# Attention's order of work: maximum scores of the next group spread over TensorE's iteration, K1 and V1 side by side

### What is the reference?

```python
# x: (1, 128, 128, 128) f32; HEADS = 8, HEAD_DIM = 32
h = layernorm(_ln_c(x)) * ln_gamma + ln_beta
Q, K, V = h @ Wq, h @ Wk, h @ Wv                  # (b, s, i, 8, 32)
G = sigmoid(h @ Wg + bg)
scores = einsum('bsihd,btihd->bihst', Q, K) / sqrt(32)
vals = G * einsum('bihst,btihd->bsihd', softmax(scores, -1), V)
x = x + vals @ Wo + bo                            # attention over s, for each column i
t = tokens of x                                   # 16384 x 128
n = _ln_t(t)
out = t + n + sum over the top 2 of 8 experts of weight_e * (gelu(n @ w1[e] + b1[e]) @ w2[e] + b2[e])
```

### Which lines change?

TensorE takes column 0 of the next group's maximum scores behind Q0, column 1 behind Q1 and column 2, as before, behind G1, where the first two stood behind the third exponential's and the third values' work. The scores and values of the group itself move too, V1 comes right behind K1, and the logits behind both. The orders of ScalarE and VectorE follow. The sync queue's program is not touched.

```diff
--- before.py
+++ after.py
@@ -32,7 +32,7 @@
 
 SLOTS, WAITING = 8, 12
 
-RING = ("XT", "G0", "V0", "Q0", "MT23", "K0", "O", "Q1", "TT", "K1", "LG", "V1", "G1", "MT01")
+RING = ("XT", "G0", "V0", "Q0", "MT23", "K0", "O", "Q1", "TT", "K1", "V1", "LG", "G1", "MT01")
 PAR = {"XT": 0, "G0": 1, "V0": 0, "Q0": 1, "MT23": 0, "K0": 1, "O": 0, "Q1": 1, "TT": 0, "K1": 0, "LG": 1, "V1": 1,
        "G1": 0, "MT01": 1}
 ACT_READS = ("XT", "G0", "V0", "Q0", "MT23", "K0", "Q1", "TT", "K1", "V1", "G1", "MT01")
@@ -621,9 +621,9 @@
 
                 if next2:
                     input_hi(g, count("XT"))
-                if 0 < g <= GROUPS:
-                    gates(g - 1, COLS - 1)
                 if next1:
+                    if g:
+                        act.wait_ge(denom_ready, COLS * g)
                     project_gate("G0", g + 1, count("G0"))
                 if here:
                     exponentials(g, 0)
@@ -631,21 +631,24 @@
                     project_v("V0", g + 1, count("V0"))
                 if next2:
                     project_qk("Q0", g, count("Q0"))
+                if 0 < g <= GROUPS:
+                    gates(g - 1, COLS - 1)
                 if here:
                     maxima("MT23", 1, count("MT23"))
-                    exponentials(g, 1)
                 if next2:
                     project_qk("K0", g, count("K0"))
                 if here:
+                    exponentials(g, 1)
                     gates(g, 0)
+                    exponentials(g, 2)
                 if next2:
                     project_qk("Q1", g, count("Q1"))
                 if 2 <= g < GROUPS + 2:
                     token_columns(g)
-                if here:
-                    exponentials(g, 2)
                 if next2:
                     project_qk("K1", g, count("K1"))
+                if next1:
+                    project_v("V1", g + 1, count("V1"))
                 if here:
                     gates(g, 1)
                 if batch_at(g, 3) is not None:
@@ -657,7 +660,6 @@
                 if 0 <= g - PAIRS_FROM_ITERATION < PAIR_DMAS:
                     load_pairs(w1_pairs, w1_map, *divmod(g - PAIRS_FROM_ITERATION, 2), w1_in)
                 if next1:
-                    project_v("V1", g + 1, count("V1"))
                     project_gate("G1", g + 1, count("G1"))
                     maxima("MT01", 0, count("MT01"))
                 if here:
@@ -986,7 +988,7 @@
                     input_lo(g, high("XT"))
                 if here:
                     column_max(g, COLS - 1)
-                if 0 < g <= GROUPS:
+                if g == GROUPS:
                     gate_values(g - 1, COLS - 1)
                 if put is not None:
                     place_in_class(put)
@@ -1000,11 +1002,10 @@
                     second_choice(counted_in)
                 if next2:
                     project_qk("Q0", g, high("Q0"))
-                if put is not None:
-                    place_tokens(put)
-                    advance(put)
-                if counted_in is not None:
-                    count_classes(counted_in)
+                if 0 < g < GROUPS:
+                    gate_values(g - 1, COLS - 1)
+                if next1:
+                    column_max(g + 1, 0)
                 if here:
                     denominators(g, 0)
                 if next3:
@@ -1013,36 +1014,38 @@
                     project_qk("K0", g, high("K0"))
                 if 0 < g < GROUPS:
                     residual(g - 1, count("O"))
-                if here:
-                    gate_values(g, 0)
-                if 0 < g < GROUPS:
                     n = token_stats(g - 1, dve_read.of(g, "O"))
                 if g < GROUPS:
                     aggregate(waiting(g - 1), 0 if next3 else COLS, 2 * COLS if g else COLS, n)
+                if next2:
+                    project_qk("Q1", g, high("Q1"))
+                if here:
+                    gate_values(g, 0)
+                if put is not None:
+                    place_tokens(put)
+                    advance(put)
+                if counted_in is not None:
+                    count_classes(counted_in)
                 if here:
                     denominators(g, 1)
                 if next2:
-                    project_qk("Q1", g, high("Q1"))
+                    project_qk("K1", g, high("K1"))
                 if next1:
-                    column_max(g + 1, 0)
-                if next2:
-                    project_qk("K1", g, high("K1"))
+                    column_max(g + 1, 1)
+                if given is not None:
+                    share_of_b(given)
+                if here:
+                    gate_values(g, 1)
                 if 2 <= g < GROUPS + 3:
                     logits_read(g)
                 if here:
-                    gate_values(g, 1)
-                if given is not None:
-                    share_of_b(given)
-                if next1:
-                    column_max(g + 1, 1)
-                if here:
                     denominators(g, 2)
+                if chosen is not None:
+                    first_choice(chosen)
                 if next1:
                     column_max(g + 1, 2)
                 if here:
                     gate_values(g, 2)
-                if chosen is not None:
-                    first_choice(chosen)
                 if g == 2:
                     split_second_bias()
 
@@ -1261,44 +1264,42 @@
                     pe.wait_ge(xn_ready, g + 3)
                     bank_free(g, "XT")
                     transpose_input(g)
+                feature("G0")
                 if here:
                     pe.wait_ge(max_done, COLS * g + COLS - 1)
                     scores_for_max(g, COLS - 1)
-                feature("G0")
-                if here:
                     attend_scores(0)
                 value("V0")
                 if next2:
                     pe.wait_ge(ring_dve, dve_read.of(g, "XT"))
                 feature("Q0")
-                if here:
-                    attend_values(0)
+                next_scores(0)
+                if here:
                     pe.wait_ge(max_done, COLS * (g + 1))
                     bank_free(g, "MT23")
                     transpose_maxima("MT23", 1)
                     attend_scores(1)
+                    attend_values(0)
                 feature("K0")
                 if 0 < g <= GROUPS:
                     pe.wait_ge(gated_ready, COLS * g)
                     bank_free(g, "O")
                     output_item(g - 1)
                 if here:
-                    attend_values(1)
+                    attend_scores(2)
                 feature("Q1")
+                next_scores(1)
                 if 2 <= g < GROUPS + 2:
                     tokens_item(g)
                 if here:
-                    attend_scores(2)
-                next_scores(0)
+                    attend_values(1)
                 feature("K1")
+                value("V1")
+                if here:
+                    attend_scores(3)
+                    attend_values(2)
                 if 2 <= g < GROUPS + 3:
                     logits_item(g)
-                if here:
-                    attend_values(2)
-                next_scores(1)
-                if here:
-                    attend_scores(3)
-                value("V1")
                 feature("G1")
                 next_scores(2)
                 if next1:
```

### What does the profiler show before the change?

How to read it: one execution, slowest core, us unless ns; L and a number is a source line. 1 busy time by engine, 2 the same in 40 slices (tenths; PEclk the granted TensorE clock), 3 DMA queues, 4 the chain that set the end, 5 groups by cost and what they waited for, 6 DMA issues and landing times.

```text
span 929.5 us, 25117 instructions
## 1 busy us (share of the span) xinstructions
PE 794.3 (85%) x8805; PEld 653.0 (70%) x8805; DVE 712.0 (77%) x1993; ACT 612.8 (66%) x1451; POOL 610.2 (66%) x697
## 2 busy tenths in 40 slices
PE   3799799999999999998989999898722999989984
PEld 2567677777777777777767777676511988988884
DVE  4678778897888888888898988988582766767673
ACT  2276566766677676676767766576421889888884
POOL 5426465447787677866768676677464777777775
PEclk9599899999999999999999999999755999999998
DMA  3364345445565545645445564444732333333330
GB/s 83 86 148 100 91 118 144 116 99 131 147 178 148 142 119 145 158 123 149 111 110 131 132 160 114 107 104 112 214 98 68 88 104 104 106 106 104 96 77 20
DMA packets 108266, 108.97 MB, mean 117 GB/s; under 512 B 15953, under 2 KB 75320, under 8 KB 108145
## 3 DMA queue, kind: packets, MB, share of 16 engines
q1 hardware_dynamic: 70657, 75.81, 33.0%
q0 software_dynamic: 9056, 17.14, 6.2%
q10 hardware_dynamic: 28432, 14.43, 5.6%
HBM read 27.15 MB, written 29.43 MB: 61 GB/s over the span
## 4 chain that ended last, share of the span: by engine, by line
PE 35%; DVE 25%; issue 10%; DMA 9%; ACT 7%; SPq 6%; POOL 6%; ACTq 0%; DVEq 0%; POOLq 0%
SPq L306 6%; POOL out_dram L517 4%; PE bank L1171 4%; PE bank L1163 4%; DMA out_dram<-result,rows_in 4%; PE bank L1156 4%; PE bank L1127 4%; PE bank L1219 3%; PE bank L1174 3%; DMA stack<-max_t 3%; DVE qk_parts L796 3%; PE bank L1129 3%; PE bank L1128 3%; PE bank L1188 3%; DVE row_max L801 2%
## 5 line engine op out<-in xcount | busy, mean ns | idle before, releaser
L517 POOL DMA_INDIRECT out_dram<-result,rows_in x155 | 153.5, 990 | 58.6 <-issue 39.3
L801 DVE TENSOR_REDUCE row_max<-bank 128x8 bf16<-128x1024 f32 x128 | 155.9, 1218 | 39.7 <-PE bank L1156 39.7
L446 POOL TENSOR_TENSOR rstd<-var_eps,pow_half 128x8 f32<-128x8 f32 (+1 forms) x36 | 55.0, 1528 | 197.9 <-DVE var_eps L772 171.9
L569 ACT ACTIVATE prob<-bank 128x1024 f32<-128x1024 f32 x128 | 131.2, 1025 | 62.9 <-PE bank L1163 62.1
L482 POOL DMA_INDIRECT placed<-payload,row_of x128 | 128.8, 1006 | 40.2 <-issue 35.8
L542 ACT ACTIVATE qk_parts<-bank 128x512 bf16<-128x512 f32 x128 | 76.5, 598 | 82.9 <-PE bank L1129 79.3
L796 DVE TENSOR_TENSOR qk_parts<-bank,qk_parts 128x512 bf16<-128x512 f32 x128 | 87.5, 684 | 40.0 <-ACT qk_parts L542 39.2
L698 ACT ACTIVATE act_h<-bank,pair_w 128x128 f32<-128x128 f32 x310 | 96.8, 363 | 16.3 <-PE bank L1377 15.7
L1127 PE MATMUL bank<-t_hi,w_hi 128*128 128x512 f32 x192 | 91.9, 479 | 16.9 <-DVE qk_parts L796 11.3
L1377 PE MATMUL bank<-in_t,pair_w 128*128 128x128 f32 x620 | 96.3, 279 | 0.2
L1388 PE MATMUL bank<-w_pairs,act_h 128*128 x620 | 95.3, 276 | 0.1
(11 more groups left out here) (155 smaller groups left out, 2055.9 us busy)
## 6 DMA issues: line engine op xcount, KB each, us to landing
stack<-qk_parts SPq DMA_DIRECT2D x384, 128.0 KB
placed<-blank ACTq DMA_DIRECT2D x31, 332.5 KB
rows_in<-placed SPq DMA_DIRECT2D x155, 66.5 KB
xres<-in_x_dram SPq DMA_DIRECT2D x32, 256.0 KB, 2.7
out_dram<-result,rows_in POOLq DMA_INDIRECT x155, 2.3
placed<-payload,row_of POOLq DMA_INDIRECT x128, 3.4
b_pairs<-blank SPq DMA_DIRECT2D x1, 1777.8 KB
stack<-max_t SPq DMA_DIRECT2D x64, 4.0 KB
```

The source lines that it names most:

```text
L517: nc.gpsimd.indirect_dma_start(out_rows, bass.IndirectOffsetOnAxis(ap=rows_in[:, t % RING_IN, NUMBER:ROW].bitcast(I32), axis=0), result[:, ...
L569: nc.scalar.activation(prob[:, c % 2], score_exp, ACT.Exp, scale=SCALE).then_inc(prob_ready, 1)
L801: nc.vector.tensor_reduce(row_max[:, c, :], score_max, AX_X, ALU.max).then_inc(max_done, 1)
```

### How fast was the old version?

| what | value |
|---|---|
| median of the runs | 935.45 us |
| the profiled execution, its own time | 931.26 us |
| its span in the trace | 929.5 us |
| TensorE busy over the span | 794.3 us, 85% |
| VectorE, ScalarE, GpSimd busy | 712.0, 612.8, 610.2 us |
| TensorE busy, 200 to 300 / 300 to 400 / 400 to 500 us | 93.09 / 93.63 / 92.16 us |
| granted TensorE clock in those stretches | 1.00 |
| experts, 740 to 930 us: TensorE busy | 163.88 us |
| column maxima L801 in 200 to 640 us | 88, four to an iteration |

### What was predicted before the run?

TensorE, 90 to 94% busy in attention's 32 iterations, was taken to set the pace. A 6.2 us wait, less 1.0 us of today's waits and a quicker build, gave 4.4 us times 30, 132 us on 935.45: 1067 us, range 1025 to 1105.

### Did it help?

Change in run time: +26.8%.

The changed kernel takes 1182.03 us (median of 4 runs, 1180.13 to 1186.05) against 937.01 us before (4 runs): 1.2678 times as long, 95% interval 1.2623 to 1.2733, or 245.0 us more. The forecast was 1067 us, with a range of 1025 to 1105.

A forecast was written before the change was run, and what follows sets the result against it.

The forecast's parts named there:

- Where the wait comes from: At column 0's scores behind Q0: TensorE asks before the next stack lands, some 6 us, and the delay repeats every iteration.
- The length of one stop: TensorE's wait for the next stack behind Q0, from 415.25 us to a landing put near 421.5: 6.2 us an iteration.
- The credit for today's waits: In each attention iteration, the 1.0 us of waits it has now is taken off the 6.2 us, leaving 5.2 us.
- the sum: Per attention iteration: 6.2 us wait, 5.2 without today's waits, 4.4 used; times 30 iterations, 132 us on 935.45.
- The discount for a quicker build: On the sync queue, ten stack issues took 7.88 us and could take 6.4: up to 1.5 us back, 4.4 us used.
- the gaps that the change closes: On TensorE, gaps ahead of the logits and V1 that the change closes, taken as inside the 4.4 us an iteration.
- The other side: Stack early in most iterations: only waits ahead of logits and projections shrink, near 915 us; faster by over 1%, chance 0.05.

### Why the direction was right and the size was wrong

**The cause.** The changed kernel is 245.0 us slower (1182.03 us, forecast 1067), in the main because TensorE now asks for the next group's stack right behind block Q0, before the DMAs that build it have landed. It stood idle there 30 times, 157.3 us in all, and worked at half its clock for a while behind each stop. The same new order with column 0 scored from a stack already there took 975.51 us, so this wait with what follows from it is worth 206.5 us. That single move made in the old kernel took 1146.46 us (one run), 211 us above the old kernel beside it. In both the wait for the stack went or came with the time.

**Where the wait comes from: right.** The prediction said that the new place of column 0's scores lies ahead of the landing, and that the delay would repeat in every iteration, as the next stack isn't started until this iteration's fourth exponential's scores and the next maxima are done. The trace has exactly this chain: maxima issued at 416.44 us, ten transfers of 0.60 us and up behind them, landing at 426.63, scores at 426.67. The Trainium skill, "DMA: Bandwidth & Descriptors", section "Rules for kernel authors", advises to issue a DMA early, compute, and wait on its semaphore late. This trace agrees: with the wait late, TensorE lost 9.4 us to maxima and nothing to the stack; with the wait early, 157.3 us.

**The length of one stop: 6.2 us forecast, 5.2 measured.** The 6.2 us were 10.3 us from the issue of the first maxima to the landing, less 4.1 us of TensorE's work up to the end of Q0. The first was about right: over 29 of the stops (the first, with twelve transfers in place of ten behind its maxima, left out) the landing came 10.1 us after the issue, 9.6 to 11.1. The second was too short: TensorE came to the wait 5.0 us after the issue on average. Where nothing held it up it took 4.1 us as before the change (issue 471.43, end of Q0 475.53) and stood for 5.63 us; in others it waited for VectorE on the way, as for 1.22 us at 419.43, and stood for 4.31. Only ahead of five of the 29 stops was its granted clock in this stretch under 1.00 (0.74 to 0.85), so slow work that hides in the stop explains the smaller part.

```profile
481.16 1.03 PE L1159 MATMUL bank<-stack 96*128 96x128 bf16 x8 [5.63 <-DMA stack<-qk_parts]
```

**The credit for today's waits: wrong.** The prediction took off "the 1.0 us of waits that an iteration has now". No row gave this figure: the waits of the old kernel from 200 to 650 us add up to 36.2 us, about 1.6 us an iteration. And they were not absorbed. The wait for the maxima fell from 9.4 to 2.9 us over the whole span (before: the first row below), the logits' for VectorE from 7.7 to nothing and the projections' for `t_lo` from 19.8 to 11.7, 22.3 us in all; but waits for `row_max` rose from 1.5 to 10.3 us, for the class counts from 11.8 to 19.8 and for the Q and K parts from 11.3 to 15.4, 20.9 us in all. TensorE's idle time rose by 155.8 us, which is the stack's wait with no credit at all. The errors on the length of the stop and on the credit cancel, so the 5.2 us that the sum had before its last discount were met, by luck.

```profile
PE bank L1163 <- DMA stack<-max_t: 9.4, 12, 1.2
PE bank L1127 <- DVE t_lo L790: 19.8, 9, 4.9
PE bank L1223 <- DVE row_count L904: 11.8, 2, 7.8
```

**The discount for a quicker build: wrong.** The sum went from 5.2 to 4.4 us an iteration, since ten issues took 7.88 us in the row used and could take 6.4. They did get quicker, 6.87 us on average over the 29 stops. But the same estimate had the stack landing 1.7 us behind the last issue's end, and it landed 2.5 us behind it (424.09 to 426.63 us). The two nearly cancel, and the discount of 0.8 us with the landing left where it was made the forecast 24 us too small.

**The step that failed most: the sum counted idle time alone.** "4.4 us times 30 iterations" prices the stop and assumes that the work around it keeps its speed. It doesn't. In the kernel before, TensorE's longest single wait between 200 and 650 us is 2.4 us, and its granted clock from 200 to 500 us is 1.00. In the changed one, right behind a stop of 4.8 us, the granted clock was 0.60 over 7.6 us, mostly at the lower level of 1.2 GHz, and the same matmuls took 99.0 us longer over the span. With the wait taken away from column 0 they took 79.2 us less (814.1 against 893.3 us); with 80 and with 112 matmuls that need nothing new put ahead of the wait, to fill the stop, the rest of the work took 58.0 and 81.0 us less. So the idle stretches at the stop cause some 80 of the 99 us. The Trainium skill, "TensorE: Matmul & The Clock Gate", section "HAM oscillation — how this bites in real kernels", describes a kernel in which the wait for each tile's DMA lets the clock fall, so that every next tile starts at half speed. This trace agrees, once an iteration: behind 29 of the 30 stops the eight scores took 1.03 us or more against 0.62, and behind the other one, at 101.02 us, the clock was down to 0.50 one microsecond later.

**The two parts don't simply add.** The fills gave back 58.0 and 81.0 us of busy time but only 30 us of the kernel's time each (1151.94 us in one run, and 1151.66), as the stop and its fill grew from 157.3 to 183.4 and 205.6 us. In the filled kernels the stack landed 10.6 and 10.5 us after the first maxima's issue, against 10.1, and the longer fill shoots past the landing in most iterations (only 7 waits are left). Both hide a part of the gain, so what the clock alone costs the kernel wasn't measured; 30 us is what either fill gained.

**The rest of the new order, some 40 us, wasn't foreseen.** The prediction took the new order's other moves for neutral or slightly good ("the gaps that the change closes"). With the wait taken away from column 0 the kernel is still 4.7% slower than before (3.8 to 5.5%); in its profiled execution TensorE idles 21.1 us more and its matmuls take 19.8 us longer. It waits 35.5 us for the maxima of columns 2 and 3, where the old one waited 9.4: their scores come earlier in TensorE's order, their transfer still stands behind the stack's ten in the sync queue. In the changed kernel itself this wait is only 2.9 us, and yet it takes 35.6 us more than the old kernel with the single move (one run): TensorE is 12.0 us longer idle and 27.6 us longer busy. One source shows in its trace and not in that of the single move: five times block G1 waits 2.2 to 2.3 us until VectorE has read K1 out of its bank, and with it the clock falls, here to 0.50 over the next 5 us, though TensorE works through them (stretch, length, busy, granted clock, DMA, GB/s):

```profile
385.98 0.79 PE L1130 MATMUL bank<-t_hi,w_hi 128*128 128x512 f32 x1 [2.27 <-DVE qk_parts L798]
```

```profile
386.00:391.00 5.00, 5.00 (x40) 0.50 0.68 183
```

How much of the 35.6 us this makes is not shown. An attempt to put the next maximum scores back late, with the rest of the new order kept, took 1053.39 us and settles nothing here: VectorE's maximum stood behind its work for placing tokens, and TensorE waited 65.0 us for it.

**The other side.** The chance for a faster kernel rested on the stack landing early in most iterations. Of the 31 times that TensorE asks for it, it was there once.

### What carries over to other kernels?

When a consumer moves forward in one engine's order, follow its producer back through the other queues, across the iteration's border, and compare the landing with the new place; here 10.2 us of issues and transfer stood against the work up to Q0, and no row of the old kernel's waits showed it, since the old order asked about 2 us after the landing on average. If the producer can't start before the same iteration's end, the difference is paid every time around. Then price the stop twice on TensorE: its idle time, and the same matmuls at the lower clock behind it; and let no existing wait be credited until the trace shows that the stop covers it.

### What did the hardware show that was not expected?

- Stops of about 5 us brought the clock down for a stretch longer than themselves: 4.84 us idle, then 7.6 us at a granted clock of 0.60 with TensorE 99% busy in it (7.52 of 7.60 us).
- The clock can fall behind a stop that has already ended, while TensorE is at work, and behind short ones too. In the kernel with 80 matmuls of fill, 2.12 us of idle time were followed by scores in 1.03 us, the slow figure, and 3.40 us by scores in 0.62 us, the fast one. The second stop cost clock as well, only later: the stretches behind it (columns as above) have 1.00 and then 0.72.

```profile
386.33 1.03 PE L1159 MATMUL bank<-stack 96*128 96x128 bf16 x8 [2.12 <-DMA stack<-qk_parts]
```

```profile
848.56 0.62 PE L1159 MATMUL bank<-stack 96*128 96x128 bf16 x8 [3.40 <-DMA stack<-qk_parts]
```

```profile
848.56:850.00 1.44, 1.44 (x22) 1.00 0.00 0
850.00:856.00 6.00, 5.95 (x60) 0.72 0.01 3
```

- Work that TensorE does for nothing can pay: 2480 additional matmuls, 145.4 us of them, made the changed kernel 30 us faster (1151.94 us in one run, against 1182.03); with 3472 of them it took 1151.66 us over four runs.
